# Relative-position bias as the moving operand, clock fillers, and one-operation mask tables in a four-layer attention and convolution kernel

### Which function is being tuned?

```python
x = x + linear_attention(_gn(x), w_qkv, w_out, b_out)      # 8 heads of 16, softmax over pixels of k
x = x + window_attention(_gn(x), qkv_w, qkv_b, bias_table)  # 16 heads of 8, 4 windows of 8x8
x = x + relu(conv3x3(_gn(x), kernel, groups=8) + bias)
x = x + conv3x3(_gn(x), W, groups=32)

# window attention
q, k, v = (qkv[:, :, 0] * SCALE, qkv[:, :, 1], qkv[:, :, 2])
attn = jnp.einsum('wihd,wjhd->whij', q, k)
bias = bias_table[REL_IDX].transpose(2, 0, 1)
attn = attn.reshape(n, NW, N_HEAD, WS, WS) + bias[None, None] + MASK[None, :, None]
attn = jax.nn.softmax(attn, axis=-1)
out = jnp.einsum('whij,wjhd->wihd', attn, v)
```

### What does the change do?

- In the guard the bias becomes the moving operand: per half, four matmuls of 512 columns with a doubled identity as weight start the sum, and the 16 score matmuls add to it, with k's columns reversed in the read. The four bias matmuls of half 0 stand ahead of the waits for q and k.
- `fill_clock` matmuls, whose result nobody reads, stand at several places of the first three steps, and three more `keep_clock` matmuls in the tail.
- Each window's table is scaled and masked by one VectorE operation from the raw table; ScalarE's scaling operation is gone, and the making of the tables is spread otherwise over the first steps.
- In the last full step VectorE takes the first maxima after the low parts of q and k; in the tail the row of maxima is issued ahead of the waits for the padded image.

```diff
@@ -101,6 +101,7 @@
         bias_f32 = sb("bias_f32", [2 * WS, HEADS * WS])
         bias = sb("bias", [2 * WS, NW, HEADS * WS], F16)
         mirror16 = sb("mirror16", [2 * WS, WS], F16)
+        twice_ident16 = sb("twice_ident16", [2 * WS, WS], F16)
         ident16 = sb("ident16", [C, C], F16)
         minus_half = sb("minus_half", [C, 4])
 
@@ -174,7 +175,6 @@
         s_out = sem("out_stored")
         s_setup_dve = sem("setup_dve")
         s_setup_pool = sem("setup_pool")
-        s_scaled = sem("table_scaled_ready")
         s_masked = sem("window_tables_masked")
         s_q_zero = sem("q_scratch_zeroed")
         s_tables = sem("small_tables_set")
@@ -242,6 +242,10 @@
             def tail(self):
 
                 return self.t >= IMAGES
+
+            def closing(self, stage):
+
+                return self.image(stage) == IMAGES - 1
 
             def first(self, stage):
 
@@ -395,10 +399,10 @@
 
             store_padded(2, 13, xn2, pad2_dram)
             store_padded(3, 12, xn3, pad3_dram)
+            load_row(Step(LAST_FULL + 1))
             sp.wait_ge(s_pad[2], 16 * 14)
             sp.wait_ge(ev["c2p"], 13)
             load_shifts(2, stack2, pad2_dram)
-            load_row(Step(LAST_FULL + 1))
             sp.wait_ge(s_pad[3], 16 * 13)
             sp.wait_ge(ev["c3p"], 12)
             load_shifts(3, stack3, pad3_dram)
@@ -422,6 +426,13 @@
 
         @block.tensor
         def _(pe):
+            def fill_clock(count):
+
+                for _ in range(count):
+                    pe.matmul(bank01[:, 0:512], p_lo[:, 0, 0:C], p_lo[:, 0, 0:512], start=True, stop=True)
+
+            pe.wait_ge(s_setup_pool, 1)
+            fill_clock(9)
             pe.wait_ge(s_lin, 16 * 5)
 
             def conv(dst, weights, stack):
@@ -448,18 +459,25 @@
                                            start=False, stop=(g == 2 * b + 1))
                 return mm
 
+            def guard_bias(c):
+
+                for g in (2 * c, 2 * c + 1):
+                    at = (g % 2) * 512
+                    by_parity = bias[:, :, QH * g * WS:QH * (g + 1) * WS].rearrange("p w (r b i) -> p w r b i", r=2, b=2)
+                    for b in range(2):
+                        pe.matmul(s_b[c][b * WS:(b + 1) * WS, at:at + 512].rearrange("p (w r i) -> p w r i", w=NW, r=2),
+                                  twice_ident16[:], by_parity[:, :, :, b], start=True, stop=False)
+
             def guard_scores(c, buf):
 
                 for g in (2 * c, 2 * c + 1):
                     for w in range(NW):
                         for r in range(2):
                             at = ((g % 2) * 8 + w * 2 + r) * WS
-                            h = QH * g + 2 * r
-                            pe.matmul(s_b[c][:, at:at + WS],
-                                      q_spread[0:STACK, buf, g, w, 2 * r:2 * r + 2, :].rearrange("p r i -> p (r i)"),
-                                      k_stack[0:STACK, buf, g, window(w)], start=True, stop=False)
-                            mm = pe.matmul(s_b[c][:, at:at + WS], bias[:, w, h * WS:(h + 2) * WS],
-                                           mirror16[:], start=False, stop=True)
+                            mm = pe.matmul(s_b[c][:, at:at + WS],
+                                           q_spread[0:STACK, buf, g, w, 2 * r:2 * r + 2, :].rearrange("p r i -> p (r i)"),
+                                           k_stack[0:STACK, buf, g, window(w)][:, ::-1],
+                                           start=False, stop=(w == NW - 1 and r == 1))
                 return mm
 
             def values(wx, buf):
@@ -482,11 +500,13 @@
                     pe.wait_ge(s_bias_hi, NW)
                     pe.wait_ge(s_bias_lo[VECTOR], 2)
                     pe.wait_ge(s_bias_lo[GPSIMD], 2)
+                wait(pe, ev["exp0"], st.last(WSM))
+                guard_bias(0)
+                pe.wait_ge(s_q_stack, 16 * COPIES * st.this(WSM))
                 pe.wait_ge(s_k_stack, 16 * COPIES * st.this(WSM))
-                pe.wait_ge(s_q_stack, 16 * COPIES * st.this(WSM))
-                wait(pe, ev["exp0"], st.last(WSM))
                 guard_scores(0, buf).then_inc(ev["g0"], 1)
                 wait(pe, ev["exp1"], st.last(WSM))
+                guard_bias(1)
                 guard_scores(1, buf).then_inc(ev["g1"], 1)
 
             def both_values(st):
@@ -555,6 +575,8 @@
                         if st.on(stage):
                             pe.wait_ge(gn_ev[i]["mom"], st.this(stage))
                     group_moments(st.t)
+                if st.t < 3:
+                    fill_clock((5, 7, 8)[st.t])
                 if st.on(CV3):
                     second_conv(st.image(CV3), ev["x3"], st.last(CV2))
                 if st.on(WPV):
@@ -566,6 +588,8 @@
                         mm = pe.matmul(v0_psum[:, ch * C:(ch + 1) * C], xn0[:, ch * C:(ch + 1) * C],
                                        lin_w[:, 2 * C:3 * C], start=True, stop=True)
                     mm.then_inc(ev["kv0"], 1)
+                if st.t == 0:
+                    fill_clock(3)
                 if st.on(WQK):
                     if st.first(WQK):
                         pe.wait_ge(s_w, 16 * 4)
@@ -582,6 +606,8 @@
                     for ch in range(2):
                         mm = pe.transpose(ket_psum[:, ch * C:(ch + 1) * C], k_exp[:, ch * C:(ch + 1) * C], c_("ident"))
                     mm.then_inc(ev["ket"], 1)
+                if st.t < 2:
+                    fill_clock((2, 4)[st.t])
                 if st.on(WSM) and st.tail():
                     row_transpose(st)
                 if st.on(WPV):
@@ -602,6 +628,8 @@
                 if st.on(LIN):
                     pe.wait_ge(ev["ctxs"], st.this(LIN))
                     pe.matmul(m_psum, ctx_t[:], lin_wo[:], start=True, stop=True).then_inc(ev["mp"], 1)
+                if st.t < 2:
+                    fill_clock(1)
                 if st.on(CV2) and not st.tail():
                     first_conv(st.image(CV2), ev["outs"], st.t - CV3 + 1)
                 if st.on(LIN):
@@ -654,6 +684,7 @@
             keep_clock(3)
             pe.wait_ge(gn_ev[2]["mom"], 16)
             group_moments(19)
+            keep_clock(3)
             wait_built(2, 14)
             pe.wait_ge(ev["x3"], 14)
             conv(c2_last, conv2_w, stack2).then_inc(ev["c2p"], 1)
@@ -781,22 +812,23 @@
                 wait(dve, s_maxrow, 16 * st.last(WSM))
                 dve.tensor_copy(max_t[:], maxt_psum).then_inc(ev["maxt"], 1)
 
-            def add_mask(w):
-
-                dve.wait_ge(s_scaled, 1)
-                dve.tensor_tensor(window_table[w].rearrange("p (h i) -> p h i", h=HEADS), table_scaled[:],
-                                  c_("mask")[:, w * WS:(w + 1) * WS].unsqueeze(1).to_broadcast([2 * WS, HEADS, WS]),
-                                  ALU.add).then_inc(s_masked, 1)
+            def window_bias(w):
+
+                raw = table_raw[:].rearrange("p (i h) -> p h i", h=HEADS)
+                dst = window_table[w].rearrange("p (h i) -> p h i", h=HEADS)
+                dve.wait_ge(s_table, 16 * 2 * WIN)
+                dve.scalar_tensor_tensor(dst, raw, 1.0 / SCALE,
+                                         c_("mask")[:, w * WS:(w + 1) * WS].unsqueeze(1).to_broadcast([2 * WS, HEADS, WS]),
+                                         ALU.mult, ALU.add).then_inc(s_masked, 1)
 
             def step(st):
                 if st.norms():
                     gn_variances(st.t)
-                if st.first(WSM):
-                    window_bias_lo(dve, 3, VECTOR)
                 if st.on(CV3):
                     output(st.image(CV3))
                 if st.first(LIN):
                     dve.tensor_copy(mirror16[:], c_("mirror"))
+                    dve.tensor_copy(twice_ident16[:], c_("twice_ident"))
                     dve.tensor_copy(ident16[:], c_("ident")).then_inc(s_tables, 1)
                 if st.on(CV2):
                     gn_apply(st.t, 2, st.image(CV2), s_pad[2], 16 * st.last(CV2))
@@ -807,12 +839,16 @@
                 if st.on(PD3):
                     gn_apply(st.t, 3, st.image(PD3), s_pad[3], 16 * st.last(PD3))
                 if st.first(WQK):
-                    add_mask(3)
+                    window_bias(3)
+                if st.first(WSM):
+                    window_bias_lo(dve, 3, VECTOR)
                 if st.on(LIN):
                     dve.wait_ge(ev["kv0"], st.this(LIN))
                     wait(dve, ev["kexp"], st.last(LIN))
                     dve.tensor_reduce(neg_kmax[:], k0_psum, AX_X, ALU.max, negate=True).then_inc(ev["kmax"], 1)
-                if st.on(WSM):
+                if st.first(LIN):
+                    window_bias(0)
+                if st.on(WSM) and not st.closing(WQK):
                     row_maxima(st, 0)
                 if st.on(WQK):
                     dve.wait_ge(ev["qkhi"], st.this(WQK))
@@ -820,6 +856,8 @@
                         r = dve.scalar_tensor_tensor(split[:, 1], psum, win_b[:, i:i + 1], split[:, 0],
```

(30 more changed lines are left out.)

### What does the profiler show before the change?

One profiled execution on the slowest core, in us unless ns is written; L12 is line 12 of the kernel. 1 busy time (PEld: TensorE's weight loads), 2 busy tenths in 40 slices (PEclk: granted clock), 3 DMA queues, 4 the chain that ended last, 5 costly groups with the idle time before them and its releaser, 6 DMA issues.

```text
span 319.3 us, 9101 instructions
## 1 busy us (share of the span) xinstructions
PE 257.3 (81%) x3561; PEld 184.9 (58%) x3561; DVE 185.8 (58%) x528; ACT 161.5 (51%) x377; POOL 104.7 (33%) x67
## 2 busy tenths in 40 slices
PE   0547487779799989989998979998988967878873
PEld 0435265666667666757685857585857545545431
DVE  4163462748576657666665656575656653437675
ACT  2444247364757554646555546555554530522573
POOL 2972204250607260606050506051515150411120
PEclk9999999999999999999999999999999995879599
DMA  5841516455877877887777677877776865650021
GB/s 148 221 182 41 123 37 125 92 111 119 187 166 183 159 165 159 191 180 192 174 177 160 166 164 179 177 181 147 191 166 162 174 168 120 144 141 18 22 64 49
DMA packets 55166, 45.70 MB, mean 143 GB/s; under 512 B 21844, under 2 KB 48340, under 8 KB 54996
## 3 DMA queue, kind: packets, MB, share of 16 engines
q1 hardware_dynamic: 55124, 45.12, 60.5%
HBM read 33.51 MB, written 11.46 MB: 141 GB/s over the span
## 4 chain that ended last, share of the span: by engine, by line
PE 39%; DMA 22%; DVE 16%; issue 7%; SPq 7%; ACT 4%; POOL 2%; ACTq 0%; DVEq 0%; POOLq 0%
PE bank L431 9%; DMA xn_scratch<-xn 7%; DMA q_spread<-max_t 5%; DMA stack<-xn_scratch 4%; SPq L323 4%; PE bank L508 4%; DVE neg_max L733 4%; DMA q_scratch<-q_split 3%; DMA k_stack<-k_scratch 3%; PE bank L564 2%; POOL rstd L1069 2%; PE bank L526 2%; PE bank L471 2%; PE bank L440 2%; PE bank L566 2%
## 5 line engine op out<-in xcount | busy, mean ns | idle before, releaser
L1069 POOL TENSOR_TENSOR rstd<-var_eps,minus_half 128x4 f32<-128x4 f32 x22 | 23.4, 1066 | 180.2 <-DVE var_eps L699 180.2
L1075 POOL TENSOR_TENSOR p_lo<-p,p_hi 128x1024 f16<-128x1024 f32 x30 | 63.3, 2129 | 24.1 <-DVE xn L708 24.1
L431 PE MATMUL bank<-stack,conv_w 128*32 128x256 f32 x768 | 50.4, 398 | 9.4 <-DMA stack<-xn_scratch 3.6
L733 DVE TENSOR_REDUCE neg_max<-bank 128x16 f16<-128x1024 f32 x32 | 39.0, 1220 | 26.8 <-PE bank L461 26.8
L928 ACT ACTIVATE p<-bank 128x1024 f32<-128x1024 f32 x32 | 32.8, 1025 | 21.6 <-PE bank L446 21.6
L458 PE MATMUL bank<-k_stack,q_spread 96*128 96x64 f16 x512 | 34.7, 193 | 3.6 <-DMA k_stack<-k_scratch 3.3
L458 PEld LDWEIGHTS bank<-k_stack,q_spread 96*128 96x128 f16 x512 | 33.2, 98 | 6.5 <-DMA k_stack<-k_scratch 5.8
L431 PEld LDWEIGHTS bank<-stack,conv_w 128*32 128x32 f32 x768 | 22.5, 112 | 24.9 <-DVE stack L754 6.9
L461 PE MATMUL bank<-mirror,bias 128*128 128x64 f16 x512 | 34.7, 193 | 0.0
L933 ACT ACTIVATE squared<-x_all 128x256 f32<-128x256 f32 x47 | 19.5, 415 | 29.7 <-DVE x_all L856 19.8
L461 PEld LDWEIGHTS bank<-mirror,bias 128*128 128x128 f16 x512 | 33.0, 98 | 1.0
(11 more groups left out here) (102 smaller groups left out, 511.7 us busy)
## 6 DMA issues: line engine op xcount, KB each, us to landing
stack<-xn_scratch SPq DMA_DIRECT2D x84, 161.0 KB, 3.4
q_spread<-q_scratch SPq DMA_DIRECT2D x48, 256.0 KB, 4.3
xn_scratch<-xn SPq DMA_DIRECT2D x28, 162.0 KB, 3.0
k_stack<-k_scratch SPq DMA_DIRECT2D x48, 64.0 KB, 4.4
q_scratch<-q_split SPq DMA_DIRECT2D x16, 128.0 KB, 4.2
k_scratch<-k_split SPq DMA_DIRECT2D x16, 128.0 KB, 3.9
out_ct<-out_sb SPq DMA_DIRECT2D x14, 128.0 KB, 2.9
x_all<-in_x SPq DMA_DIRECT2D x1, 1024.0 KB, 13.1
```

Of the source, the lines that this page charges most:

```text
L431: mm = pe.matmul(dst[QC * g:QC * (g + 1)], weights[:, dy, g, :], stack[:, g, dy:dy + SIDE, 0:SIDE], start=(dy == 0), stop=(dy == TAP - 1))
L733: dve.tensor_reduce(neg_max[:, cut], s_b[c][:].rearrange("p (a j) -> p a j", j=WS), AX_X, ALU.max, negate=True).then_inc(ev[f"max{c}"], 1)
L1069: pool.tensor_tensor(rstd[:, batch % 2], var_eps[:], minus_half[:], ALU.pow).then_inc(batch_ev["rstd"], 1)
L1075: pool.tensor_tensor(p_lo[:, wx, :], p[:, wx, :], p_hi[:, wx, :], ALU.subtract).then_inc(ev[f"plo{wx}"], 1)
```

### How fast was the old version?

| | before |
|---|---|
| median of three runs | 320.74 us |
| profiled execution: its own time / its span | 321.12 us / 319.3 us |
| PE (matmul) busy | 257.3 us, 81% |
| PE weight load / VectorE / ScalarE / GpSimd busy | 58% / 58% / 51% / 33% |
| PE busy from 0 to 40 us, from 88 to 216 us, from 280 to 319 us | 18.6 of 40, 118.6 of 128, 27.1 of 39 us |
| granted clock 0 to 216 us, 264 to 280 us, 280 to 319 us | 1.00, 0.70, 0.82 |

### What was expected?

Bound in the first three steps by a serial chain across the engines, later mostly by PE. Fillers 5.5, tables 1.7, guard 1.5 and tail 0.5 us sum to 9.2 us saved, so 311.5 us, range 307 to 317 us.

### Faster or slower?

The kernel now needs 3.3% less time.

The changed kernel took 306.38 us (median of five runs, 306.11 to 310.98) and the kernel before 318.23 us in the same session (315.53 to 324.92). The ratio is 0.967, with a 95% interval of 0.961 to 0.973. By the ratio that is 10.5 us less; the two medians are 11.9 us apart. A second measurement gave 308.91 us against 319.42 us, ratio 0.973 (0.964 to 0.983).

What follows compares the result with a forecast made beforehand.

Steps and rivals of the forecast that it cites:

- Fillers: First three steps: matmuls run while PE idles bring back most of 7.5 us of excess, counted as 5.5 us.
- The excess it was taken from: Early steps: extra time of slow pieces, 2.3 us in step 0, 3.9 us in step 1, 1.4 us in step 2.
- some first pieces would stay slow: First steps: the first pieces may still be slow, one reason to count only 5.5 us.
- Tables: First steps: ScalarE's 1.72 us scaling leaves the chain, VectorE's new operations fall mostly into its waits; gain 1.7 us.
- Guard: Steady steps: about 1.9 us per image instead of 2.2 us; gain 1.5 us over all steps.
- the pairs of bias matmuls: Steady steps: bias matmuls to different halves run together, so eight take 4 x 0.21 us.
- the costlier guard that was feared: Steady steps: unpaired bias matmuls cost 2.8 us per image, 10 us in all; slower by over 2% had chance 0.04.
- the scores: Steady steps: the 32 score matmuls per image take half of the old guard's 2.2 us.
- the wait for the stack: Steady steps: this DMA wait, 3.6 us and left alone by the change, takes part of what PE saves.
- Tail: End of the kernel: a gain of 0.5 us, stated without working.

### Why the time fell, and where the prediction was right and wrong

The main cause is the fillers, matmuls without a reader that keep PE busy in the first three steps. They are worth 5 us up to batch 4 in the traces and 2 to 4 us of the final time. (A batch is the group normalisations of one step, counted from 0 and found in a trace by GpSimd's reciprocal deviations.) Batch 4 came at 60.5 to 62.6 us in six executions with fillers and at 65.4 to 68.1 us in three without; the means are 61.6 and 66.5 us. Taking the fillers out of the changed kernel moved the ratio to the kernel before from 0.967 (0.973 in a second measurement) to 0.980 (0.975 to 0.986), and adding them alone to the kernel before gave 0.993. The mechanism is TensorE's clock: the first k matmuls took 1.22 us and now take 0.70 us, as fast as in the steady steps, with PE kept busy ahead of them. By the Trainium skill, page "TensorE: Matmul & The Clock Gate", section "What's actually happening", the array runs at 1.2 GHz after idling and at 2.4 GHz after sustained work; the two durations and the later granted clock agree.

The second cause is the tail (the row of maxima loaded earlier, three more matmuls that keep the clock, the first maxima later in step 16), worth 3.8 us in the traces: the stretch from batch 16 to 21 took 50.1 us on average in four executions that had all three tail edits (48.8 to 52.2 us), and 53.9 us in four that had none (51.6 to 55.5 us). In time it counts as much as the fillers: undoing it in the changed kernel gave a ratio of 0.980 (0.971 to 0.990), and alone in the kernel before it gave 0.993. The clearest part is the clock around the three extra matmuls: from batch 18 to 20 every trace that has them took 10.0 us, and the four without any tail edit took 11.3 to 12.4 us, at a granted clock of 0.59 to 0.85. With only these matmuls taken out of the changed kernel that stretch took 10.2 us, and batch 18 to 21 took 15.7 instead of 14.2 us. PE's wait for the last row of maxima fell from 2.0 to 0.6 us; that a fall of the clock follows this wait was seen in some traces and not in others. One edit alone did not show clearly in time.

The rest is in the steady steps: 187.5 us between batch 4 and 16 in four executions with the old guard (each score matmul followed by one with the bias as weight), 185.5 us in five with the new one. The ranges overlap (185.4 to 189.5 and 184.2 to 186.4 us), so 2 us is the best reading and not a settled one. PE's wait for k in that stretch does not overlap: 1.3 to 3.9 us with the old guard, 0.2 to 0.7 us with the new one. In the tail, too, the new guard's executions were about 2 us shorter on average, again with ranges that overlap; in time the guard alone showed no gain (318.53 us beside 318.15 us).

Point by point:

- The prediction was 311.5 us, range 307 to 317 us; measured against the 320.74 us it started from, the ratio 0.967 means 310.2 us, while the median itself was 306.38 us, just under the range, beside a before of 318.23 us. It forecast a gain of 9.2 us; by the ratio it was 10.5 us. The total held better than its terms: a tail priced far too low made up for tables priced too high, and that was luck.
- Fillers, 5.5 us for matmuls of the first steps brought back to full speed: right in mechanism and near in size, 5.0 us at batch 4. (The excess it was taken from, 2.3, 3.9 and 1.4 us, adds up to 7.6 us and not 7.5 us.) That some first pieces would stay slow was right too: the output matmul of step 0 still took 1.23 us. It took for granted that the early gain reaches the end: fillers alone gave a ratio of 0.993, about 2 us.
- Tables, 1.7 us for ScalarE's scaling leaving the chain while VectorE's new operations "fall mostly into its waits": this step failed, as it priced the scaling at its whole length. In the kernel before, the scaling ended at 15.83 us and PE's path to the same ScalarE operation at 15.77 us, so taking it away gained under 0.1 us there, and VectorE's third table operation, 1.83 us, came to stand ahead of the variances. Without fillers the new tables left batch 1 at 21.20 us against 21.18 us. Only with fillers, when PE's path is shorter, does the scaling cost something: batch 1 came at 20.49 us with fillers and the old tables and at 19.29 and 19.43 us in the changed kernel, where the first table operation of 1.92 us (it waits for the table's DMA and starts at 11.0 us) held the operand of the next matmul back by about 0.3 us. At batch 3 the two versions differ by 1.3 and 0.3 us (45.1 and 46.1 against 46.3 us).
- Guard, 1.5 us because PE would need 1.9 us per image instead of 2.2 us: the pairs of bias matmuls run together as forecast, so the costlier guard that was feared did not come, but it takes 2.25 us where it took 2.03 us, so the saving of PE time failed. The mis-sized term is the bias matmuls, 0.55 us per half instead of 0.42 us; the scores are close, 0.57 us for 16 instead of 0.55 us. What gain there is shows in the wait for k, behind which only half 0's scores are left: from batch 4 to 16 it was 0.2 to 0.7 us against 1.3 to 3.9 us with the old guard. No run changed the order alone. The forecast that the wait for the stack would take part of the saving is not borne out: it was 3.6 us before and 0.8 us after, and 0.8 to 2.0 us in the other traces with the old guard.
- Tail, 0.5 us: mis-sized by far, 3.8 us in the traces and 2 to 4 us in time. The prediction gave no working for it and left out that the clock had been low in that stretch (0.56, 0.94, 0.73 and 0.89 in four parts of it from 264 us on) and could be kept up.

What stays open: single additions to the kernel before give 0.993 (fillers), 0.993 (tail) and no clear gain (guard), together under 5 us, where the whole change gives 10.5 us. Single removals from the changed kernel cost up to 1.3% each, and up to 0.7% against its second measurement. The parts may help each other, or the scatter of executions may hide their sum; no run tells which.

### What carries over to other kernels?

Where one engine runs a serial chain with long gaps, compare its operations' durations in that stretch with the same operations later; where they differed by a factor of 1.7, as here, idle-time fillers were worth more than shortening the work. An operation taken off the chain gains only up to the path that ends beside it, here 0.06 us of 1.72 us, and moved to another engine it costs nothing only if that engine's next needed result does not stand behind it. So look at what else the next operation waits for, what follows in program order and when the operand lands. Attribute a many-part change by stretches between landmarks over several executions, as single timings of the parts need not add up, and check that a difference lies behind the place of the edit.

### What did the runs show of the hardware that was not expected?

- The granted clock fell again in the middle of filled steps: to 0.85 between 16 and 24 us with fillers running, and once more at 56 to 63 us, where there are none; without fillers a like stretch came at about 62 to 69 us. The place moved from execution to execution of the same kernel: in the second execution of the changed kernel the clock was low from about 14 to 21 us and not again before the tail.
- The page reads the granted clock as 9, that is full, for the first 40 us of the kernel before, while matmuls took 1.22 us that later took 0.70 us. The durations are the surer sign.
- One VectorE operation that scales, masks and reorders 128x1024 values took 1.92 us; the mask addition alone, from an operand already in order, took 2.36 us for two. ScalarE showed the like: 1.95 us for the scaling that reorders, 1.05 us for a copy of as many values in order.
- Narrow matmuls whose neighbours reload weights were not slower than wide ones: 64 matmuls of 64 columns with 64 weight loads took 2.03 us, 8 of 512 columns and 32 of 64 columns took 2.25 us.
